# The first expert layer's two DRAM tables renumbered, partition first

## The chip, the cores and the metric

The kernel runs on one core of a Trainium2 chip. The metric is the device time of one execution in microseconds; the median of the runs shown is what counts. A profiled execution of the kernel before was taken beside them.

## What is computed

The reference is a stack of four post-norm layers over 2048 tokens of width 128 (two batches of 1024). Each layer is an attention of some kind, a layer norm, a feed-forward part and a layer norm. The feed-forward part of the first layer is the one that the change is in, a layer of eight experts that choose their tokens:

```python
xt = x.reshape(N, D)                                  # N = 2048, D = 128
scores = softmax(xt @ Wr, axis=-1)                    # 8 experts
G, idx = top_k(scores.T, k)                           # k = 512 tokens for each expert
X_in = xt[idx]
h = gelu(einsum('ekd,edh->ekh', X_in, W1) + b1[:, None, :])
X_e = einsum('ekh,ehd->ekd', h, W2) + b2[:, None, :]
out = zeros((N, D)).at[idx.reshape(-1)].add((G[..., None] * X_e).reshape(E * k, D))
```

The result is added to the layer's input and normalised. Then come a windowed attention with a quantised linear layer, a tree attention with a sign linear layer, and a graph attention with a second expert layer.

## The kernel before, in words

On the chip a token is a place (partition p, tile t): the tile `x` is [128, 16, 128], and token 128·t + p of the input stands in partition p, tile t. All matrix work is done on such tiles of 128 tokens. Five engines run their own instruction lists and meet at semaphores; the order on each is written by hand. SyncE (SP) issues the plain DMAs, GpSimd (POOL) the indirect ones.

The first expert layer is `chosen_experts`. Expert 0 is computed for all tokens ("dense"); experts 1 to 7 are computed for their 512 chosen tokens only. This document numbers these seven e = 0 to 6, as the code does. Their data pass through DRAM:

- `rows_d` (m_rows in the profile) is one table of 2048 rows of 136 numbers (544 bytes): a token's 128 normalised values and its 8 gates. SP writes it with four DMAs of x (L928) and one of the gates G (L930).
- VectorE and TensorE make seven lists of 512 token numbers (`slots`). The number of the token at place (p, t) is read from a table of constants, `c_index`, loaded into `index`. Only these lists know how rows are numbered.
- POOL gathers each expert's rows with four indirect DMAs of 128 rows (L955, `gather`), 28 in all.
- TensorE turns and multiplies them; VectorE weighs the result (L1270, `weigh`).
- POOL scatters each expert's 512 result rows of 512 bytes with four indirect DMAs (L962, `scatter`) into a table of the expert's own, `sums_d[e]` (m_sums in the profile), 2048 rows of 512 bytes. These seven tables were filled with zeros early in the kernel (L294, 28 DMAs).
- SP reads each table back whole (`read_back`). For e = 0 to 5 this is one DMA of 1 MB (L939); for e = 6 it is four DMAs of 256 KB, one for four tiles each (L943). VectorE adds the first six to `acc` (L1256, `add_fetched`), and the last one inside the next layer norm (L899, `join`), four tiles at a time. Between the two VectorE makes the scaled weights of a later stage (L1844 to L1866).

The order of the read-back on SP is set by these lines:

```python
for e in range(SPARSE):
    sp.wait_ge(scattered[e % 4], scatters(e) + 16 * ST)
    sp.wait_ge(summed, max(1, e - 2))
```

A read of table e is thus issued once all scatters of expert e have landed. POOL issues the 28 gathers first and then the 28 scatters, those of expert e once VectorE has weighed it. SP has nothing else to do in this stretch. After the read-back VectorE goes through the layer norm `ln1` four tiles at a time, and all later stages follow from it.

Of the kernel before, what the change touches and what calls it, by code (L numbers as in the profile page):

```python
# [808 lines left out]
def chosen_experts(nc, sb, sem, k, name, E, F, capacity, x, xT, x_ready, acc, G, G_ready, x16, x16_ready, x16_lower, early, w1_d, b1_d, w2_d, b2_d, index_d, bits_d,  # L809
# [97 lines left out]

        return fetches(e) + 16 * ST * (e // 4)

    rows = rows_d.rearrange("(t p) w -> p t w", p=128)  # L910
    sums = [d.rearrange("(t p) d -> p t d", p=128) for d in sums_d]

    def bc(a):
        return a.unsqueeze(1).broadcast_to([128, NT, E])
# [1778 lines left out]
def program(nc, a, out):  # L2693
    with ExitStack() as ctx:
# [70 lines left out]
        def routed(name, E, prefix, ln, biased):  # L2765
# [4 lines left out]
        r0 = routed("m0", 8, "L0_ffn_", ln0, False)  # L2770
        rows = nc.dram_tensor("m0_rows", (N, D + 8), FP32, kind="Internal").ap()
        m0 = chosen_experts(nc, sb, sem, k, "m0", 8, 512, max(4, -(-N * 2 // 8)), x, xT, ln0.x_ready, acc, r0.G, r0.G_ready, xs0.x16, xs0.chunk_ready, xs0.lower, early,
                            *first, a["c_index"], a["c_bits"], rows, sums, x_loaded, banks)
        ln1 = layer_norm(nc, sb, sem, k, "ln1", acc, m0.join, x, xT, banks[0:2])
# [120 lines left out]
```

## Time and profile before

| what | value |
|---|---|
| median of 3 runs | 1066.67 us (1066.54 to 1069.79) |
| the profiled execution, its own time | 1069.13 us |
| span of its trace, first to last instruction | 1067.3 us |
| TensorE busy in the span | 865.2 us, 81% |
| VectorE, ScalarE, GpSimd busy | 743.5, 615.7, 421.6 us |
| DRAM read and written | 23.43 MB and 11.34 MB |

The profiled execution has 1.8 us outside its span. It took 2.5 us more than the median of the runs, 0.23%. Busy times are averages over stages that have different limits. The stretch that the change touches is short: the last 28 scatters begin at 505 us and the layer norm behind them starts at about 560 us.

### The profile page before, as it was taken

To read this page: it belongs to the slowest core of one execution; us is meant where nothing else is said; L and a number is where in the kernel's file an instruction comes from. 1 tells how busy PE (TensorE), PEld (TensorE's weight loads), DVE (VectorE), ACT (ScalarE), POOL (GpSimd) and SP (SyncE) were. 2 spreads that over 40 slices of the span, in tenths; PEclk is the share of its full clock that TensorE was granted. 3 is DMA by queue.
4 is the path that set the end of the run, shared out by engine and by line. 5 is a ranking of instruction groups with operands and counts; after the bars stand their busy time and mean duration, and the time that the engine had idled before them with its cause. 6 is when DMAs were issued, how large, how long until landed. Compare 5 with 4: busy or idle time off the path is not lost.

```text
span 1067.3 us, 22508 instructions
## 1 busy us (share of the span) xinstructions
PE 865.2 (81%) x7640; PEld 630.7 (59%) x7640; DVE 743.5 (70%) x1814; ACT 615.7 (58%) x1145; POOL 421.6 (40%) x497
## 2 busy tenths in 40 slices
PE   5799999999999997787924767997454369999994
PEld 3587778788777886564612754333334337776763
DVE  4677777777777754767768857344656678888886
ACT  3565665666566655225706237885431647888885
POOL 2554455455445523156746030000621723353442
PEclk9899999999999996898965556999667569999998
DMA  6720000100000001211560000000000000001001
GB/s 197 249 88 22 1 20 0 35 0 0 0 0 0 1 2 42 65 33 42 161 185 0 1 1 1 2 2 2 0 0 1 9 12 13 29 20 29 20 10 40
DMA packets 37819, 35.55 MB, mean 33 GB/s; under 512 B 6568, under 2 KB 28544, under 8 KB 37760
## 3 DMA queue, kind: packets, MB, share of 16 engines
q1 hardware_dynamic: 35968, 31.00, 9.7%
q0 software_dynamic: 1792, 3.79, 1.3%
q8 instruction: 35, 0.57, 0.2%
q14 instruction: 24, 0.20, 0.1%
HBM read 23.43 MB, written 11.34 MB: 33 GB/s over the span
## 4 chain that ended last, share of the span: by engine, by line
PE 49%; DVE 19%; POOL 12%; ACT 9%; issue 7%; DMA 2%; POOLq 0%; SPq 0%; DVEq 0%; ACTq 0%
PE psum L495 9%; PE psum L467 5%; PE psum L1486 4%; PE psum L481 4%; PE psum L1498 4%; POOL m_w L1454 3%; ACT x L190 3%; PE psum L2210 3%; POOL m_sums L962 2%; PE psum L447 2%; ACT area L2325 2%; DVE a_nmax L650 2%; POOL area L695 2%; PE psum L442 2%; DVE area L642 2%
## 5 line engine op out<-in xcount | busy, mean ns | idle before, releaser
L579 ACT ACTIVATE area<-psum,a_nmax 128x128 f32<-128x128 f32 (+2 forms) x192 | 104.8, 581 | 110.6 <-DVE a_nmax L650 96.7
L495 PE MATMUL psum<-area 128*128 128x129 f32 x1152 | 157.4, 282 | 3.2 <-DVE acc L661 1.8
L695 POOL TENSOR_TENSOR area<-area 128x512 f32<-128x512 f32 x64 | 81.1, 1267 | 181.0 <-DVE area L643 180.9
L495 PEld LDWEIGHTS psum<-area 128*128 128x128 f32 x1152 | 138.6, 192 | 13.4 <-issue 3.9
L650 DVE TENSOR_REDUCE a_nmax<-psum 128x1 f32<-128x128 f32 (+7 forms) x128 | 97.0, 758 | 70.9 <-PE psum L470 68.9
L181 POOL TENSOR_TENSOR ln_rstd<-ln_var_eps,half_exponent 128x4 f32<-128x4 f32 (+2 forms) x38 | 40.1, 1055 | 219.8 <-DVE ln_var_eps L176 219.2
L467 PE MATMUL psum<-area 128*128 128x512 f16 (+3 forms) x576 | 115.9, 329 | 5.1 <-ACT area L551 3.6
L1582 DVE TENSOR_TENSOR area<-area 128x512 f16<-128x512 f32 x128 | 88.4, 732 | 27.4 <-ACT area L1553 24.2
L1486 PE MATMUL psum<-area 128*128 128x512 f16 x384 | 96.9, 390 | 6.7 <-POOL area L1460 4.3
L589 ACT ACTIVATE area<-psum 128x128 f32<-128x128 f32 (+2 forms) x192 | 87.0, 489 | 25.9 <-PE psum L481 25.9
L1547 ACT ACTIVATE area<-psum,m_b1T 128x512 f32<-128x512 f32 x128 | 85.3, 687 | 28.8 <-DVE area L1582 18.4
L1498 PEld LDWEIGHTS psum<-area 128*128 128x128 f16 x1536 | 91.0, 98 | 16.0 <-issue 1.3
L1498 PE MATMUL psum<-area 128*128 128x128 f16 x1536 | 96.1, 219 | 1.1 <-DVE acc L1596 1.1
L190 ACT ACTIVATE x<-acc,ln_shift,ln_rstd 128x128 f32<-128x128 f32 x112 | 45.7, 483 | 79.5 <-POOL ln_shift L185 79.5
L198 PE MATMUL psum<-ident,x 128*128 128x128 f32 x96 | 26.8, 434 | 77.7 <-ACT x L190 77.7
L481 PE MATMUL psum<-ident,area 128*128 128x128 f32 x576 | 85.2, 275 | 2.7 <-ACT area L579 0.7
L1454 POOL TENSOR_SCALAR m_w<-m_w 128x256 f32<-128x256 f32 x32 | 39.8, 1243 | 102.3 <-PE psum L1498 102.3
L467 PEld LDWEIGHTS psum<-area 128*128 128x128 f16 x576 | 55.2, 98 | 38.5 <-DVE area L643 3.7
L2325 ACT ACTIVATE area<-psum 128x1024 f32<-128x1024 f32 x72 | 69.8, 1021 | 13.9 <-PE psum L2210 12.7
L481 PEld LDWEIGHTS psum<-ident,area 128*128 128x128 f32 x576 | 65.8, 141 | 18.0 <-ACT area L589 7.8
L702 POOL TENSOR_TENSOR area<-area 128x512 f16<-128x512 f32 x64 | 73.9, 1157 | 0.4 <-ACT area L542 0.4
L1553 ACT ACTIVATE area<-area 128x512 f16<-128x512 f32 x128 | 72.9, 619 | 0.0
(322 smaller groups left out, 1697.4 us busy)
## 6 DMA issues: line engine op xcount, KB each, us to landing
m_sums<-area SPq DMA_DIRECT2D x28, 256.0 KB, 3.7
m_w<-L_ffn_W_in SPq DMA_DIRECT2D x32, 128.0 KB, 2.2
area<-L_ffn_W_in SPq DMA_DIRECT2D x15, 256.0 KB, 3.3
x<-L_attn_x_in SPq DMA_DIRECT2D x4, 256.0 KB, 4.4
m_rows<-x SPq DMA_DIRECT2D x4, 256.0 KB, 2.4
area<-m_sums SPq DMA_DIRECT2D x4, 256.0 KB, 5.6
out<-x SPq DMA_DIRECT2D x4, 256.0 KB, 2.3
area<-L_attn_w_aq_in SPq DMA_DIRECT2D x1, 512.0 KB, 6.3
```

Source lines behind the costliest of these rows:

```text
L467: last = nc.tensor.matmul(S[slot + half][:, 0:hi - lo], qT[:, qp, b, 128 * i:128 * i + 128], kT[:, kp, b, lo:hi], start=(qp + kp == 0), st ...
L481: last = nc.tensor.transpose(TR[no % 2][:, 128 * j:128 * j + 128], P[:, p % 2, 512 * g + 128 * j:512 * g + 128 * j + 128], k.ident[:, :])
L495: last = nc.tensor.matmul(o, PT[:, no % RING, j, :], vo[:, b, 4 * g + j, 0:129], start=(g == 0 and j == 0), stop=(4 * g + j == ORDER[p]))
L579: last = nc.scalar.activation(P[:, p % 2, 512 * hf:512 * hf + m], S[sl + hf][:, 0:m], ACT.Exp, bias=nmax[:, p % 2:p % 2 + 1])
L589: nc.scalar.activation(PT[:, no % RING, 0:m, :], TR[no % 2][:, 0:128 * m].rearrange("p (j q) -> p j q", j=m), ACT.Copy).then_inc(ptd, 1)
L650: nc.vector.reduce_max(nmax[:, p % 2:p % 2 + 1], pairs[p % 2][:, 0:128 * (ORDER[p] + 1)], AX.X, negate=True).then_inc(maxd, 1)
L695: nc.gpsimd.tensor_tensor(qk32[:, r % 2, :], t1[:, (r + 1) % 2, :], t2[:, (r + 1) % 2, :], ALU.add).then_inc(qk_sum, 1)
L1486: last = nc.tensor.matmul(U[n % 4], w1h[:, slot, wp, 128 * f:128 * f + 128], x16[:, xp, 512 * c:512 * c + 512], start=(wp + xp == 0), stop ...
L1498: last = nc.tensor.matmul(Y[l % 2][:, 128 * j:128 * j + 128], hT[:, l % 4, hp, f, 128 * j:128 * j + 128], w2h[:, slot, wp, 128 * f:128 * f ...
L1547: nc.scalar.activation(h32[:, n % 4, :], U[n % 4], ACT.Gelu, scale=1.0 / WS, bias=b1T[:, bass.ds(2 * FB * turn + FB * (l // 4) + f, 1)]).t ...
L1582: nc.vector.tensor_tensor(hT[:, l % 4, 1, f, :], h32[:, n % 4, :], hT[:, l % 4, 0, f, :], ALU.subtract).then_inc(low_done, 1)
L2325: nc.scalar.activation(P[:, i % RING, 2 * p:2 * p + 2, :].rearrange("p c n -> p (c n)"), triples[m % 3], ACT.Exp).then_inc(ed, 1)
```

## The change

The two DRAM tables get another row order. Before, the token at place (p, t) has row 128·t + p, so that the 16 rows of a partition lie 128 rows apart. After, it has row 16·p + t, so that the 16 rows of a partition lie next to each other. The constants from which the lists are made change with it. The number, the size and the order of all instructions and DMAs stay as they are, and so does what is computed; the DRAM addresses differ.

```diff
@@ -907,8 +907,8 @@
-    rows = rows_d.rearrange("(t p) w -> p t w", p=128)
-    sums = [d.rearrange("(t p) d -> p t d", p=128) for d in sums_d]
+    rows = rows_d.rearrange("(p t) w -> p t w", p=128)
+    sums = [d.rearrange("(p t) d -> p t d", p=128) for d in sums_d]
@@ -2878,7 +2878,7 @@
         "c_index": np.concatenate([np.tile(np.arange(128)[None, :], (128, 1)), np.tile(np.arange(4)[None, :], (128, 1)),
-                                   p + 128 * np.arange(16)[None, :]], axis=1).astype(np.float32),
+                                   16 * p + np.arange(16)[None, :]], axis=1).astype(np.float32),
```

In the read of a whole `sums` table (L939) a partition takes 16 pieces of 512 bytes before and one run of 8 KB after. In the reads of four tiles (L943) it takes four pieces of 512 bytes before and one run of 2 KB after. The writes of `rows` still consist of pieces of 512 bytes (x) and 32 bytes (G), since a row of that table is 544 bytes; a gather still takes rows of 544 bytes and a scatter rows of 512 bytes. The zero fill (L294) was laid out partition first already and is not touched.

## Rows read from the trace of the kernel before

**Rows 1.** The page's part 4: the chain that ended last, by engine.

```profile
PE 49%; DVE 19%; POOL 12%; ACT 9%; issue 7%; DMA 2%; POOLq 0%; SPq 0%; DVEq 0%; ACTq 0%
```

**Rows 2.** The chain of work, 536 to 580 us: start, us, what.

```profile
542.01 6.28 DMA m_sums<-area,m_slots
...
548.37 6.26 DMA area<-m_sums
...
554.72 2.50 DVE acc L1256 x4
...
559.89 0.70 DVE acc L899
```

**Rows 3.** Timeline of VectorE, 540 to 570 us: start, us, instruction [idle before].

```profile
540.85 2.49 DVE L1256 TENSOR_TENSOR acc<-acc,area 128x512 f32<-128x512 f32 x4
548.20 2.50 DVE L1256 TENSOR_TENSOR acc<-acc,area 128x512 f32<-128x512 f32 x4 [4.86 <-DMA area<-m_sums]
...
566.27 0.69 DVE L899 TENSOR_TENSOR acc<-acc,area 128x512 f32<-128x512 f32 x1
```

**Rows 4.** Waits of SP's queue, 400 to 600 us: total, times, longest.

```profile
SPq L939 <- DMA m_sums<-area,m_slots: 37.6, 5, 12.4
```

**Rows 5.** Timeline of SP: read e = 0, read e = 4, the four of e = 6.

```profile
513.06 0.80 SPq L939 DMA_DIRECT2D area<-m_sums  x1
...
541.67 0.67 SPq L939 DMA_DIRECT2D area<-m_sums  x1
...
549.39 4.24 SPq L943 DMA_DIRECT2D area<-m_sums  x4
```

**Rows 6.** Line L939: us from issue to landing of its six reads.

```profile
DMA to landing us min/median/max: 6.2/6.4/6.7
```

**Rows 7.** Timeline of POOL: last scatter of e = 0, 3, 5 and 6.

```profile
509.80 0.97 POOL L962 DMA_INDIRECT m_sums<-area,m_slots  x1 [0.30 <-issue]
...
528.91 1.48 POOL L962 DMA_INDIRECT m_sums<-area,m_slots  x1 [0.30 <-issue]
...
542.01 0.97 POOL L962 DMA_INDIRECT m_sums<-area,m_slots  x1 [0.30 <-issue]
...
547.12 0.97 POOL L962 DMA_INDIRECT m_sums<-area,m_slots  x1 [0.31 <-issue]
```

**Rows 8.** DMA, 543.2 to 546.6 us: packets, MB; queue 1 is SP's.

```profile
DMA packets 450, 0.92 MB, mean 271 GB/s; under 512 B 0, under 2 KB 0, under 8 KB 450
q1 hardware_dynamic: 450, 0.92, 96.6%
```

**Rows 9.** DMA, 546.6 to 548.4 us; queue 0 is POOL's.

```profile
q0 software_dynamic: 128, 0.26, 43.2%
```

**Rows 10.** DMA, 541.6 to 548.3 us: read e = 4; share of 16 engines.

```profile
q1 hardware_dynamic: 528, 1.05, 56.8%
```

**Rows 11.** DMA, 36 to 52 us: zero fill, 2 KB in each partition.

```profile
q1 hardware_dynamic: 3204, 5.85, 102.9%
```

**Rows 12.** DMA, 10 to 12.5 us: first loads, 4 KB in each partition.

```profile
q1 hardware_dynamic: 283, 1.03, 102.3%
```

**Rows 13.** Line L943: us from issue to landing of its four reads; tile m_rows, SP: the same.

```profile
DMA to landing us min/median/max: 5.3/5.6/6.1
...
DMA to landing us min/median/max: 2.4/2.4/3.0
```

**Rows 14.** Timeline of POOL and TensorE: gathers of e = 0 (first, fourth), and its turn.

```profile
462.59 1.25 POOL L955 DMA_INDIRECT area<-m_rows,m_slots  x1 [16.41 <-DVE m_slots L1220]
...
466.92 0.94 POOL L955 DMA_INDIRECT area<-m_rows,m_slots  x1 [0.30 <-issue]
...
476.32 0.63 PE L1078 MATMUL psum<-ident,area 128*128 128x128 f32 x4
```

**Rows 15.** Windows: us, busy (instructions) by engine, PEclk, DMA share, GB/s.

```profile
600.00:610.00 10.00, 8.05 (x39) 6.86 (x38) 6.38 (x20) 1.05 (x3) 0.98 (x2) 0.50 0.00 0
...
812.55:829.62 17.07, 9.07 (x69) 7.73 (x68) 11.61 (x49) 2.39 (x4) 6.56 (x8) 1.00 0.00 1
```

## The prediction

> **What bounds the kernel now.** I began with the page. The chain that ended last runs half over TensorE and leaves 2% of the span, some 21 us, to DMA [rows 1]. This change alters no instruction, only DRAM addresses, so it can pay only where a DMA is on that chain, and the next view was the chain around the first expert layer. There the reader is to see two long DMA pieces in a row: 6.28 us for the last scatter of e = 5 (to 548.29), then 6.26 us for the read of table e = 5 (548.37 to 554.62), and behind it VectorE's sum, the ten small instructions for the weights, and the first `join` at 559.89 [rows 2]. VectorE's own line agrees: it stood still 4.86 us before the sum of e = 4 and 4.02 us before that of e = 5 (548.20 + 2.50 to 554.72), each time for a read [rows 3].
>
> Next, SP's waits. Five of the reads waited for scatters, 37.6 us in all [rows 4]. The reads go out at 513.06 (e = 0), 541.67 (e = 4) and 548.37 (e = 5) [rows 2, 5], which is (548.37 - 513.06)/5 = 7.06 us from one to the next, while one takes 6.2 to 6.7 us to land [rows 6]. So a read goes out less than a microsecond after the one before it has landed, although nothing in the code makes it wait for that. The DMA windows show why. POOL had finished issuing the last scatter of e = 5 at 542.98 [rows 7]. From 543.2 to 546.6 all 450 packets are SP's, none is POOL's [rows 8]; then 128 packets of POOL's queue pass in the next 1.8 us [rows 9]. A scatter that is behind a read in flight waits until the read is through. The last scatter of e = 6 met no read: issued by 548.09, it released SP at 549.39, 1.3 us later [rows 5, 7]. For e = 5 it took 5.3 us. Reads and scatters therefore form one chain, read, scatter, read, and each of the six 1 MB reads is on it in full.
>
> The Trainium skill (DMA: Bandwidth & Descriptors, "Queues, rings and completion order") says that a DMA engine takes turns between queues packet by packet. By that rule the scatters would slip between the read's packets and only the last read's own gain would count. The windows do not show turns taken here.
>
> **The read.** Part by part, the one edit that touches something on the chain is the read of `sums`: 16 runs of 512 bytes become one run of 8 KB. A read of 1.05 MB keeps the 16 engines busy 56.8% of 6.7 us = 3.81 us [rows 10]. No row shows runs of 8 KB. The nearest are the zero fill, 2 KB runs with the same 8 KB from partition to partition, 102.9% of 16 us for 5.85 MB = 2.81 us per MB, 2.95 us for 1.05 MB [rows 11]; and the first loads, 4 KB runs from DRAM, 102.3% of 2.5 us for 1.03 MB, 2.61 us for 1.05 MB [rows 12]. The read is nearer to the loads, in direction and length. So it gains 0.86 us (as the fill) to 1.20 us (as the loads). Beside it, the 512-byte copies into m_rows land 256 KB in 2.4 us [rows 13]; a quarter of 3.81 is 0.95, which leaves 1.45 us fixed, while a read has 6.4 - 3.8 = 2.6 us outside its transfer. Some of that 1.1 us may be the start of 2048 pieces and go too; I count 0 to 0.3 of it. D, the gain of one read, is then 0.86 to 1.5 us, taken as 1.2.
>
> The skill's same page ("Specifications") gives 512 bytes as the shortest transfer at full rate. By that, D would be 0 and the sum 1066.7 us. Here the trace speaks against it, 3.81 against 2.61 us for the same bytes, but the loads read other data at another time, so it stays a rival.
>
> **What the reads then wait for.** With D = 1.2 the distance between reads falls to 7.06 - 1.2 = 5.86 us, and read e = 5 would go out at 513.06 + 5 x 5.86 = 542.4. That is before its scatters are even issued: POOL ends at 542.01 + 0.97 = 542.98 [rows 7], at a pace set by VectorE, TensorE and its own 0.97 + 0.30 us for one scatter, none of which changes. So something else is late next, the scatters themselves. Without a read in the way they land 1.3 us after POOL (e = 6); the first read went out at 513.06, 2.3 us after POOL's fourth scatter (509.80 + 0.97) [rows 5, 7]. I take 1.6, nearer to the scatter that is like these. Read e = 3 goes out at 528.91 + 1.48 + 1.6 = 532.0, read e = 5 at the later of 532.0 + 2 x 5.86 = 543.7 and 542.98 + 1.6 = 544.6. The two meet at D = 0.75; above this a faster read brings only its own landing. Read e = 5 lands at 544.6 + 6.26 - 1.2 = 549.65 instead of 554.62. Gain: 5.0 us. Bounds: D = 1.5 and 1.3 us give 549.05, 5.6 us; D = 0.86 and 2.3 us give 550.7, 3.9 us.
>
> **What is behind it.** The sum of e = 4 moves from 548.20 to about 543.9 and is done by 546.4, before 549.65. `join` follows the sum of e = 5 at the same 5.17 us, at 554.8 [rows 2]. It also needs the first read of e = 6. That goes out when the scatters of e = 6 have landed. These now meet read e = 5 (544.6 to about 549) instead, so they land at about 550 to 550.6, up to 1.2 us later than 549.39 [rows 5]. The four reads no longer stand behind the 1 MB read as they did, with 5.3 to 6.1 us to landing; a 256 KB copy alone has 2.4 us [rows 13]. 550.6 + 3 = 553.6 is before 554.8, with 1.2 us of cover; the other three joins come 2.1 us apart, to 566.27 [rows 3], and have more. If the cover is gone, the join comes at 550.6 + 6.1 = 556.7, gain 3.2 us.
>
> **The rest costs nothing.** The constants keep their size. The writes of `rows` keep their runs and go only farther apart; they land within 2.4 to 3.0 us [rows 13], and the first gather, at 462.59, had stood 16.41 us waiting for VectorE's list, not for them [rows 14]; behind them SP issues only loads of weights. The gathers read 544 bytes a row as before. Those of e = 0 are issued by 467.86 and first used at 476.32 [rows 14], 8 us of cover; later ones have more. The scatters write 512 bytes a row as before but 8 KB apart from partition to partition. The fill writes at that same distance at 2.81 us per MB [rows 11], so I count 0; a bound is 0.5 us on the landing behind POOL, which is inside the 1.3 to 2.3.
>
> **Sum.** The profiled execution took 1069.13 us, with a span of 1067.3; less 5.0 us it is 1064.1. The median of the runs is 2.5 us lower, so I set the same 5.0 us against it: 1061.7 us. The likeliest case's own range is 1061.1 to 1062.8. What a measurement can tell from no change is about 0.3%, 3.2 us: faster begins under 1063.5, slower over 1069.9.
>
> **The rivals.**
> - A (0.60), as above: 1061.7.
> - B (0.14), reads gain little, or the scatters do not follow them. For: POOL's queue may be held by something else than SP's data, since nothing in the code ties the two. With D = 0.3 the chain stays one of reads: 6 x 0.3 = 1.8 us, 1064.9. If only the last read counts, 1.2 us, 1065.5. Against: rows 8 and 9, and 0.86 us as the lesser of two rates.
> - C (0.08), reads do not quicken at all, 512-byte runs being full rate already: the change does nothing, 1066.7. Against: rows 10 to 12.
> - D+ and D-, TensorE's clock. The span behind 560 us is not rigid: the granted clock is 0.50 (1.2 GHz) of full speed from 600 to 610 us with TensorE busy 8.05 of 10, and 1.00 (2.4 GHz) in a stretch of 17.07 us from 812.55 [rows 15]. A start 5 us earlier can move such stretches. Where TensorE is on the chain 10 us at full clock are worth up to 8 us. D+ (0.05): one such stretch more, 3 us, 1058.7. D- (0.09): stretches are lost. To end slower it must cost 5.0 + 3.2 = 8.2 us, that is the 9.07 us of TensorE work of the stretch at 812 us nearly doubled: 1066.7 - 5.0 + 9.1 = 1070.8. Half of D- ends within 0.3%.
> - E (0.04), scattered writes 8 KB apart are slow and hold the chain. It decides only if the last scatter of e = 5 lands 9.6 us after POOL (542.98 to 552.6, where read e = 5 lands at 557.7, 3.1 us later than now) instead of 1.3. Now four scatters pass in 1.8 us [rows 9]. They would have to take about 10, five times longer: 1070. Against: the fill at that distance.
>
> **How the numbers follow.** Faster: A, D+ and a little of B, 0.66. Within 0.3%: B, C and half of D-, 0.25. Slower: the other half and E, 0.09. The range takes in A with the downstream clock, B and C: 1058.7 to 1066.8, which leaves out E, D- in the main and what is beyond D+.
>
> **What would show it.** Read e = 5 goes out at 544 to 545.5 and a 1 MB read lands in about 5.2 us, at 2.6 to 3.0 us of 16 engines' time. The reads from e = 2 on go out within 2.3 us of POOL's last scatter of their expert, so that SP waits for POOL and not for the read before. VectorE's two waits of 4.86 and 4.02 us change: the first all but goes (543.3 to 543.9), the second is some 3 us. The first join starts at about 554.8, and the layer norm 5 us earlier. I am wrong if a read's engine time stays at 3.8 us (C); if it falls and the reads still go out one landing apart (B); if the first join waits for a read of e = 6; if the scatters land later than 2.3 us after POOL with no read in flight (E); or if the 5 us are there at 560 us and not at the end (D).

## The result and the profile after

| | median | runs |
|---|---|---|
| before | 1068.3 us | 11 (1066.54 to 1070.16) |
| changed | 1066.16 us | 11 (1064.14 to 1067.37) |
| ratio | 0.9977 | 95% interval 0.9967 to 0.9987 |

The changed kernel is 0.23% faster, 2.5 us, with an interval of 1.4 to 3.5 us. The sign was forecast, the size was not: 5.0 us, and 1061.7 us where 1066.16 was measured. The three runs from which the forecast took its 1066.67 us lay 1.6 us under the median of the eleven. The profiled execution of the changed kernel has a span of 1064.9 us.

The chain around the layer, part by part. First the page's part 4 of the changed kernel, the chain by engine (DMA had 2% before, [rows 1]):

```profile
PE 50%; DVE 19%; POOL 12%; ACT 9%; issue 7%; DMA 1%; POOLq 0%; SPq 0%; DVEq 0%; ACTq 0%
```

Then its chain of waits from 536 to 580 us, as start, duration and what:

```profile
543.63 2.83 DMA m_sums<-area,m_slots
...
546.48 5.02 DMA area<-m_sums
...
556.77 0.69 DVE acc L899
```

These three answer to lines of [rows 2]. The last scatter of e = 5 now takes 2.83 us of the chain instead of 6.28, the read of table e = 5 5.02 instead of 6.26, and the first join starts at 556.77 instead of 559.89, 3.1 us sooner. The forecast had 554.8. VectorE's timeline shows the two waits for reads, 0.94 and 3.20 us; they were 4.86 and 4.02 [rows 3]:

```profile
545.89 2.50 DVE L1256 TENSOR_TENSOR acc<-acc,area 128x512 f32<-128x512 f32 x4 [0.94 <-DMA area<-m_sums]
551.59 2.50 DVE L1256 TENSOR_TENSOR acc<-acc,area 128x512 f32<-128x512 f32 x4 [3.20 <-DMA area<-m_sums]
```

The read itself, line L939 of the changed kernel: first the duration of its issue on SP in ns (min/median/max), then us from issue to landing, which was 6.4 [rows 6] (the landing of two of these six reads is recorded; in the other profiles of the changed kernel it is 4.9 to 5.3 us but for one of 7.0):

```profile
L939 SPq DMA_DIRECT2D area<-m_sums x6: 319/320/327, 512.0 to 546.5; - x6
...
DMA to landing us min/median/max: 5.0/5.0/5.0
```

One read gains 1.4 us, as the forecast's 0.86 to 1.5 had it, but from other places. The DMA view from 540.5 to 545.9 us holds read e = 4 whole:

```profile
q1 hardware_dynamic: 144, 1.05, 59.8%
```

That is 59.8% of 5.4 us = 3.23 us of the 16 engines, in 128 packets of 8 KB and 16 small ones, against 3.81 us and 528 packets before [rows 10]. The transfer of this read gains 0.58 us. The five other 1 MB reads of the same profile took 2.8 to 3.4 us of the engines, and the first five reads of the kernel before 3.5 to 4.0, so one read can stand 0.3 us off the mean of its kind. The other 0.8 us lie outside the transfer. About 0.5 us of them are in front of it: the first packet came 1.49 us behind the issue before and 0.99 now, while SP's issue itself took 0.67 us before [rows 5] and 0.32 now.

The scatters still stand behind a read in flight. In the changed kernel from 542.5 to 544.4 us:

```profile
DMA packets 81, 0.66 MB, mean 349 GB/s; under 512 B 0, under 2 KB 0, under 8 KB 0
...
q1 hardware_dynamic: 81, 0.66, 92.6%
```

All 81 packets are SP's, of 8 KB each, and none is POOL's, though POOL was issuing scatters. Read e = 4 had gone out at 540.51. POOL's fourth scatter of e = 5 was issued from 543.63 to 544.60:

```profile
540.51 0.32 SPq L939 DMA_DIRECT2D area<-m_sums  x1
```

```profile
512.44 0.97 POOL L962 DMA_INDIRECT m_sums<-area,m_slots  x1 [1.79 <-DVE area L1270]
...
543.63 0.97 POOL L962 DMA_INDIRECT m_sums<-area,m_slots  x1 [0.30 <-issue]
```

Two things differ from the forecast here. POOL ends the scatters of e = 5 at 544.60, not at 542.98 [rows 7], and read e = 5 goes out 1.88 us behind it, not 1.6. The first comes from TensorE. These are windows of equal length and place in both profiles, the kernel before and then the changed one (us; busy by engine PE, PEld, DVE, ACT, POOL; granted clock):

```profile
502.50:506.00 3.50, 3.50 (x22) 1.89 (x23) 2.80 (x7) 2.69 (x5) 2.19 (x3) 1.00 0.16 40
```

```profile
502.50:506.00 3.50, 3.50 (x9) 1.22 (x8) 2.03 (x6) 1.57 (x3) 2.19 (x3) 0.52 0.17 40
```

After TensorE had stood still for 2.07 us, up to 502.4, the granted clock was 0.52 in the second (near 1.2 GHz) and 1.00 in the first (2.4 GHz). The weighing of e = 1 ended 1.6 us later for it, and every scatter behind it too, as POOL's wait of 1.79 us at 512.44 shows. Nothing that the change touches had differed up to there except the addresses of the rows and of the gathers. Whether the fall is the change's work or chance had to be tried.

The second comes from read e = 4. POOL had issued the last scatter of that expert by 538.26, and the read went out only 2.24 us later, at 540.51. Read e = 5 followed it 5.97 us later. The last step is thus still one from read to read: a read's 5.0 us to landing and 1 us more for the scatters that stood behind it.

### The profile page after: what moved, and what is told of

The parts are those of the page before. It is cut to its first block, busy times and chain, and to the rows that moved or that the text cites. A ratio compares the mean times of both kernels' runs of the same rounds, so it can differ in the third digit from the quotient of the medians.

```text
span 1064.9 us, 22502 instructions
## 1 busy us (share of the span) xinstructions
PE 867.9 (81%) x7640; PEld 633.0 (59%) x7640; DVE 742.8 (70%) x1814; ACT 616.5 (58%) x1145; POOL 423.3 (40%) x497
## 4 chain that ended last, share of the span: by engine, by line
PE 50%; DVE 19%; POOL 12%; ACT 9%; issue 7%; DMA 1%; POOLq 0%; SPq 0%; DVEq 0%; ACTq 0%
PE psum L495 10%; PE psum L467 5%; PE psum L1486 4%; PE psum L481 4%; PE psum L1498 4%; POOL m_w L1454 3%; ACT x L190 3%; PE psum L2210 3%; POOL m_sums L962 3%; PE psum L447 2%; ACT area L2325 2%; DVE a_nmax L650 2%; POOL area L695 2%; PE psum L442 2%; DVE area L642 2%
```

## The experiments

All ratios are to the kernel before, run on the same chip. To compare executions whose earlier stages took different times, I count from the end of the first weighing (the fourth L1270) to the first join. It is 55.28 us in the profile before and 52.24 in the profile after; the forecast amounts to 50.3.

### Both kernels once more

The kernel before, unedited:

> The kernel before, once more. It shows how far one execution of it lies from another, above all the two things in which the two profiles differed beside the reads: when read e = 0 goes out behind POOL's fourth scatter (2.3 us in the profile of before, 1.3 us in that of after), and whether TensorE's clock falls for one stretch at about 502 us (not in the profile of before, but in that of after, where it put all scatters from e = 1 on 1.6 us later). Theory 1 (both are chance, and nothing of the change): ratio 1.000; read e = 5 goes out one chain of reads after read e = 0, 35.3 us, even if the clock falls at 502 us, since there the scatters have room. Theory 2 (the dip at 502 us comes from the change): it never shows here.

Measured 1.0000 (0.9988 to 1.0012). The changed kernel, unedited:

> The changed kernel, once more. Theory 1 (scatters set the last read; chance shifts them): ratio 0.9977 within 0.001; read e = 5 goes out 1.3 to 2.3 us behind POOL's last scatter of e = 5, wherever that is; if the clock does not fall at 502 us POOL ends at about 543 us and the first join starts at about 555.2, if it falls 544.6 and 556.8. Theory 2 (the change brings the dip): it shows again, and the first join starts at 556.8.

Measured 0.9973 (0.9962 to 0.9984), 1.7 to 4.1 us. Its clock had fallen again (0.62 from 499.5 to 504 us), the other's had not.

### Only the reads, only the lists

Only the reads renumbered:

```diff
 rows = rows_d.rearrange("(t p) w -> p t w", p=128)
-sums = [d.rearrange("(t p) d -> p t d", p=128) for d in sums_d]
+sums = [d.rearrange("(p t) d -> p t d", p=128) for d in sums_d]
```

> Only the reads of the sums tables take 8 KB runs; lists, gathers, scatters and the table of rows keep the old numbering. The kernel therefore adds rows to the wrong tokens. Theory 1 (the whole gain is the read's): as the changed kernel, ratio 0.9977, a read lands in 5.0 us. Rival (rows 8 KB apart make gathers or scatters slower and took back the missing half of the 5 us): faster than the changed kernel, 0.9955.

Measured 0.9963 (0.9950 to 0.9976); a read lands in 5.0 us. The changed kernel with only this edit taken back:

```diff
 rows = rows_d.rearrange("(p t) w -> p t w", p=128)
-sums = [d.rearrange("(p t) d -> p t d", p=128) for d in sums_d]
+sums = [d.rearrange("(t p) d -> p t d", p=128) for d in sums_d]
```

> Only lists, gathers, scatters and the table of rows get the new numbering; the reads of the sums tables keep pieces of 512 bytes, 64 KB apart. The kernel therefore adds rows to the wrong tokens. Theory 1: as the kernel before, ratio 1.000, a read lands in 6.4 us. Rival (scattered rows cost something): slower, 1.001 to 1.0025.

Measured 0.9991 (0.9975 to 1.0007). So the gain is the read's, and the scattered addresses of gathers and scatters cost nothing that these runs can tell. The intervals of f_read and of the changed kernel overlap widely; a cost of 1 us would not show. In f_read nothing differs from the kernel before until the first read at 512 us, and its clock fell too (0.53 from 502.5 to 506), which speaks for chance.

The profile of f_read also shows the scatter without a read in front of it. POOL took 2.16 us over the issue of the last scatter of e = 5, where the profile after has 0.97, and ended at 545.86. That is 4.97 us behind the issue of read e = 4 (540.89), about when a read lands. Read e = 5 then went out 1.29 us behind POOL.

The profile of f_lists brought something unasked. Its first join came 52.85 us behind the weighing, with reads as slow as before. In its chain of waits the scatter takes 2.51 us:

```profile
540.49 2.51 DMA m_sums<-area,m_slots
543.07 7.58 DMA area<-m_sums
```

Read e = 4 had gone out at 540.83, and POOL's last scatter of e = 5, issued by 541.46, still got in front of its packets. Read e = 5 then followed 2.2 us behind read e = 4 and took 7.58 us, since it stood behind it. So with slow reads too a scatter can pass if it comes early enough: POOL ended 0.63 us behind the issue of read e = 4 here, 1.31 us in the profile before (541.67 and 542.98, [rows 5, 7]), where it did not pass. The difference is worth about 2 us at the join, 52.85 against 55.28.

### Reads cut to a quarter

```diff
-sp.dma_start(fetched[e % 4], sums[e][:, :, :]).then_inc(early.loaded[e % 4], 16)
+sp.dma_start(fetched[e % 4][:, 0:4, :], sums[e][:, 0:4, :]).then_inc(early.loaded[e % 4], 16)
```

In the kernel before:

> The kernel before, but each of the reads of the tables e = 0 to 5 takes only the first four of the 16 tiles (256 KB for 1 MB), so that three quarters of these sums are left out. It takes the reads out of the chain. Theory (before, the reads are the chain; with shorter ones the scatters are): read e = 5 goes out 1.3 to 2.3 us behind POOL's last scatter of e = 5, at about 544.6 where POOL ends at 543, lands in about 3 us, the first join starts at about 553, 6.5 us earlier: ratio 0.993 to 0.995. Rival (what holds a scatter back is not the read in front of it): read e = 5 goes out where it did, only its own landing is shorter, 3.4 us: ratio 0.9965.

Measured 0.9931 (0.9911 to 0.9951). In the changed kernel:

> The changed kernel, but each of the reads of the tables e = 0 to 5 takes only the first four of the 16 tiles, so that three quarters of these sums are left out. Theory (in the changed kernel the scatters already set the last read): only the landing of the last read gets shorter, from 5.0 to about 2.7 us: 2.3 us faster than the changed kernel, ratio to before 0.995, the same as the kernel before with short reads to 0.5 us. Rival (reads still are the chain in the changed kernel): some 5 us faster than the changed kernel, 0.9925.

Measured 0.9940 (0.9924 to 0.9955). The two are alike, as the theory had it. From the changed kernel to a_short it is 3.5 to 4 us, where the theory had 2.3 and its rival 5, and the interval holds both. In the profile of a_short read to join is 2.0 us shorter than in the changed kernel (8.34 for 10.34), and POOL to read 1.0 us (1.31 for 2.33), which the theory had left out. The chain of b_short, 540 to 556 us:

```profile
541.88 2.24 DMA m_sums<-area,m_slots
544.13 2.71 DMA area<-m_sums
```

POOL ended at 542.84, and the read went out 1.29 us later (a_short: 1.31), against 5.39 us in the kernel before with POOL's end at nearly the same time. Nothing but the length of the reads was changed. This shows that it is the read in flight that holds the scatter, and what a scatter takes when none is.

The profile of b_short shows one thing more that holds a scatter. Read e = 2 went out at 525.86, 2.98 us behind POOL's last scatter of that expert (522.88), though read e = 1 had landed at 520.07; read e = 4 went out 2.38 us behind POOL, with read e = 3 landed 2.1 us before POOL's end. From 522.9 to 525.8 us the DMA view has one packet of 16 KB of a queue that is neither SP's nor POOL's, which the profile calls instruction:

```profile
q8 instruction: 1, 0.02, 2.1%
```

It kept one of the 16 engines for 0.98 us, up to 524.80, while the other 15 had finished their share of the scatter, and the scatter's last packet, of 4 bytes, came right behind it. Such a packet passes three times in this stretch in all 18 profiles, from 0.5 us before to 3.5 us behind POOL's last scatters of e = 0, e = 2 and e = 4. In the profile after, the third ends at 539.43, and read e = 4 goes out 1.08 us later. Where the packet falls into a landing, the read comes 1.0 to 1.3 us behind its end. It stands behind the 2.3 us of read e = 0 too, from which the forecast took its upper bound: there the packet ended at 511.80 and the read went out at 513.06. In the six profiles of the two unedited kernels in which read e = 0 went out 1.3 us behind POOL, the packet began at the earliest 0.3 us before the read.

### VectorE's dense sums spread

```diff
-        for q in range(CHUNKS):
-            add_dense(q)
         for e in range(1, SPARSE):
             lower(e, 0)
             lower(e, 1)
             if e + 1 < SPARSE:
                 x_lower(e + 1)
+            if e < 3:
+                add_dense(2 * e - 2)
             for f in range(2, FB):
                 lower(e, f)
             weigh(e - 1)
+            if e < 3:
+                add_dense(2 * e - 1)
```

In the kernel before:

> The kernel before, but VectorE's four sums of the dense expert are spread between its steps for e = 1 and 2 and no longer stand in one piece of about 5 us in front of them. Now TensorE stands still 2.07 us there, and the clock can fall. The scatters from e = 1 on then come some 2 us earlier. Theory (before, the scatters have 3 to 4 us of room behind the reads): no gain, ratio 0.999 to 1.000. Rival (the scatters' pace sets both kernels): 2 us faster, 0.998.

Measured 0.9958 (0.9943 to 0.9974), 4.5 us faster. My expectation was wrong, and the rival's 2 us too. POOL's timeline of this kernel tells one reason, beside the same stretch of the kernel before:

```profile
499.78 1.78 POOL L955 DMA_INDIRECT area<-m_rows,m_slots  x1 [0.31 <-issue]
501.86 1.00 POOL L962 DMA_INDIRECT m_sums<-area,m_slots  x1 [0.30 <-issue]
```

```profile
499.32 3.27 POOL L955 DMA_INDIRECT area<-m_rows,m_slots  x1 [0.30 <-issue]
...
505.39 1.37 POOL L962 DMA_INDIRECT m_sums<-area,m_slots  x1 [1.00 <-issue]
```

The first scatter starts at 501.86 instead of 505.39. One gather took 3.27 us in the kernel before, and the longest here takes 1.78 us. How the order on VectorE does this is not shown: the long gather began in the last 1.2 us of the block of sums (496.28 to 500.56) and ran 2.0 us past it, while two gathers that lay wholly inside the block took 0.94 us each. The chain begins with the first scatter, so all of it moved 3.7 us forward (read e = 0 at 509.36 instead of 513.06). I had priced the edit only by TensorE's standstill. In this profile, too, the last scatter of e = 5 got in front of read e = 4. In the changed kernel:

> The changed kernel with the same edit of VectorE's order. Theory (in the changed kernel the last read waits for the scatters, and these for TensorE and VectorE; three of three profiles with fast reads had TensorE's clock fall at about 502 us, 1.6 us lost): it gains the 2.07 us of TensorE's standstill and, where the clock fell, up to 1.6 us more: 2 to 3.5 us faster than the changed kernel, ratio to before 0.994 to 0.9955; POOL's last scatter of e = 5 ends 2 to 3.5 us sooner behind the first weighing. Rival (the chain of reads still has some 1 us to give): no more than 1 us faster than the changed kernel.

Measured 0.9931 (0.9912 to 0.9950). That is 0.0046 under 0.9977, 4.9 us rather than 2 to 3.5. The first reason holds here too: the first scatter starts at 502.25 instead of 505.32, and the first join at 553.05 instead of 556.77. The second does not: POOL ended 3.50 us behind the issue of read e = 4, and read e = 5 went out 2.52 us behind POOL. With this edit on both sides, the renumbering brings 0.9931 against 0.9958, about 0.27% again, but the two intervals overlap a little.

### Six more profiles, to separate chance from change

Each is one execution of an unedited kernel. First:

> The kernel before, one more look, to count two chances: does the clock fall at about 502 us (so far 0 of 2 profiles of this kernel, 5 of 8 over all kernels that are alike up to there), and does the last scatter of e = 5 get in front of read e = 4 (0 of 2 here, 1 of 3 with slow reads)? Where neither, the first join starts 55 us behind the first weighing; where the scatter gets in front, 52.9.

> The changed kernel, one more look. If the dip at 502 us is chance, it may be missing here; then POOL's last scatter of e = 5 ends 38.4 us behind the first weighing instead of 40.0 and the first join starts 50.7 behind it instead of 52.3. If the dip is the change's own, 40.0 and 52.3 again.

Then, since the two disagreed with the theory that the fall belongs to the changed kernel, two more of each:

> The kernel before, one more look. Theory: three kinds of execution, by chance. Without a fall of the clock at 502 us the first join starts 55 us behind the first weighing, with it 57; where the last scatter of e = 5 gets in front of read e = 4, 53 to 55. Rival: other values than these, which would mean that something else sets it.

> The changed kernel, one more look. Theory: without a fall of the clock at 502 us 51.9 us from the first weighing to the first join, with it 52.2 to 52.6; read e = 5 goes out 1.3 us behind POOL where no read is in flight and up to 3 us where read e = 4 still is. Rival: 50.2 us, read e = 5 always 1.6 us behind POOL, as forecast.

> The kernel before, a last look: 55, 57, or 53 to 55 us from the first weighing to the first join, as above.

> The changed kernel, a last look: 51.9 or 52.2 to 52.6 us from the first weighing to the first join, as above.

All profiles of the two kernels, in us. "POOL" is the end of POOL's fourth scatter of e = 5, "read" the issue of read e = 5, "weighing" the end of the first:

| kernel, profile | clock fell at about 502 | weighing to POOL | POOL to read | read to join | weighing to join | join to end |
|---|---|---|---|---|---|---|
| before | no | 38.37 | 5.39 | 11.52 | 55.28 | 507.42 |
| b_again | no | 38.38 | 5.06 | 11.45 | 54.89 | 508.33 |
| b_look | yes | 39.99 | 4.77 | 12.34 | 57.10 | 507.83 |
| b_look2 | yes | 40.06 | 4.43 | 11.38 | 55.87 | 508.04 |
| b_look3 | yes | 40.00 | 5.37 | 11.58 | 56.95 | 506.72 |
| after | yes | 40.07 | 1.88 | 10.29 | 52.24 | 508.16 |
| a_again | yes | 39.92 | 2.35 | 10.26 | 52.53 | 507.54 |
| a_look | no | 38.38 | 2.96 | 10.56 | 51.90 | 507.45 |
| a_look2 | no | 38.38 | 2.17 | 10.15 | 50.70 | 505.88 |
| a_look3 | yes | 40.07 | 2.31 | 10.42 | 52.80 | 507.94 |

For the clock, here is the window of b_look (kernel before) and then that of a_look (changed kernel):

```profile
502.50:506.00 3.50, 3.31 (x8) 1.20 (x9) 2.33 (x7) 1.24 (x2) 2.19 (x3) 0.51 0.16 40
```

```profile
500.50:505.00 4.50, 3.58 (x23) 2.00 (x24) 3.74 (x9) 2.74 (x5) 3.19 (x3) 1.00 0.13 31
```

The fall is not the change's work, as far as ten profiles tell. It shows in three of five profiles of either kernel, and costs both the same 1.6 us up to POOL's end and 1.2 to 1.6 at the join. The forecast was made from a profile without it and met one with it. That it costs the kernel before as much was not expected: the scatters were to have room behind the reads, with 35.3 us from read e = 0 to read e = 5 even so, and b_look has 37.3. There reads e = 0 and e = 1 go out 1.34 and 1.39 us behind POOL, so the chain of reads begins only behind them. Without the fall the changed kernel has 51.90 and 50.70 us to the join, where 50.7 and then 51.9 had been expected. Set against each other kind by kind, the join gains 3.8 us without the fall (55.1 to 51.3) and 4.1 us with it (56.6 to 52.5), 4.0 us over all. Of these, 2.7 come from POOL to read (means 5.0 and 2.3) and 1.3 from read to join (means 11.65 and 10.34).

The same profiles tell what sets read e = 5 in the changed kernel. Read e = 4 goes out 2.24 to 3.02 us behind POOL's last scatter of its expert (mean 2.62), held by the 16 KB packet, and read e = 5 goes out 5.97 to 6.29 us behind read e = 4 (mean 6.05), though POOL's end lies anywhere from 3.3 to 4.1 us behind that read. POOL needs 6.34 us from the one expert's last scatter to the next one's, and 2.62 + 6.05 - 6.34 = 2.33 us is the mean of POOL to read.

### A faster version

The weights of the next stage in the wait for read e = 5. The lines that take them out of their old place are left out here:

```diff
         for e in range(SPARSE - 4, SPARSE - 1):
+            if e == SPARSE - 2:
+                s.before_last_sum(dve)
             add_fetched(e)
```

> The changed kernel, with VectorE's scaled weights (L1844 to L1866, 2.7 us) made while it waits for the read of table e = 5, not between that sum and the first join. Theory: the join would start 2.7 us sooner, at 554.1 in the profile of the changed kernel, but the first read of e = 6 lands at 555.2 there, so it gains 1.5 us: ratio to before 0.9955 to 0.9965. Rival (the reads of e = 6 already hold the join in the changed kernel): no gain, 0.9975.

Measured 0.9944 (0.9926 to 0.9963), a little more than expected. Read to join is 8.74 us where the changed kernel has 10.3, which is the 1.5 us. The chain of waits shows what holds the join now, the first read of e = 6:

```profile
550.28 2.99 DMA area<-m_sums
553.37 0.70 DVE acc L899
```

With both edits of VectorE's order, and read e = 5 in four pieces with a semaphore each. VectorE then waits for one piece at a time; those lines are left out:

```diff
-            if e < SPARSE - 1:
+            if e < SPARSE - 2:
                 sp.dma_start(fetched[e % 4], sums[e][:, :, :]).then_inc(early.loaded[e % 4], 16)
+            elif e == SPARSE - 2:
+                for c in range(NCH):
+                    ts = slice(4 * c, 4 * c + 4)
+                    sp.dma_start(fetched[e % 4][:, ts, :], sums[e][:, ts, :]).then_inc(part[c][0], 16)
```

> All together: the changed kernel, the dense sums spread, the weights made in the wait, and the read of e = 5 in four pieces of 256 KB each added as it lands. Theory: the sum of e = 5 no longer holds the join, the first read of e = 6 does; in the profile with the dense sums spread that is at about 551.8 instead of 553.05: 1.3 us more than that kernel, ratio to before 0.991 to 0.9925.

Measured 0.9906 (0.9886 to 0.9927), 10.0 us faster than before, where 0.991 to 0.9925 had been expected. Its median is the lowest of all, though its interval overlaps that of a_dense_late.

## Why the prediction was wrong in size

- **What bounds the stretch.** Right: the chain read, scatter, read. The windows in which no packet of POOL's passed stood behind it, and b_short shows it: with short reads the wait falls from 5.39 to 1.29 us. Not for the first reads in every execution, though: where the clock fell, reads e = 0 and e = 1 went out 1.3 to 1.4 us behind POOL and waited for no read. The packet-by-packet turns of the Trainium skill (DMA: Bandwidth & Descriptors, "Queues, rings and completion order") would have let the scatters through. The trace still does not agree: 81 packets in 1.9 us, none of them POOL's.
- **The gain of one read.** 1.2 us forecast, 1.4 measured. The transfer's gain was over-sized, 0.58 us in the read compared for 0.86 to 1.20, because neither nearest row was a read of 8 KB runs: 3.23 us for 1.05 MB (2.8 to 3.4 over six reads) against 2.95 and 2.61. What lies outside it was under-sized, 0.8 us for 0 to 0.3. The Trainium skill's 512 bytes for full rate (same page, "Specifications") did not decide here: 3.81 us became 3.23.
- **What the reads then wait for.** This step failed. The forecast let read e = 5 go out 1.6 us behind POOL, as if no read were in flight. It took 1.6 us behind POOL for read e = 3 and the chain's 5.86 us from there on, and left read e = 4 out. That read goes out 2.6 us behind POOL on average, a 16 KB packet being in the scatter's way, and read e = 5 follows it 6.05 us later. In the profile after, read e = 4 goes out at 540.51 and lands 5 us later; the scatter, issued by 544.60, falls into its last microsecond before landing. So the reads, and not POOL, still set read e = 5. The five profiles have 1.9 to 3.0 us from POOL to read, mean 2.3 for the forecast's 1.6, and read e = 2, which was to go out within 2.3 us of POOL, has 3.4 in the profile after. That is 0.7 us. Another 0.4 is the kernel before, 5.39 in the profile and 5.0 on average. These two make the 5.0 us at the join the 4.0 that the ten profiles show.
- **The scatters' pace.** Taken as fixed, at 542.98. It has two values in the ten profiles, 38.4 and 40.0 us from the first weighing to POOL's end, set apart by a fall of the clock behind TensorE's standstill of 2 us; f_read and a_short have a third, 41.2, by one scatter whose issue took 2.16 us. D- had placed such falls only behind 560 us, while one in front of it was 1.6 of the 2.0 us by which the first join of the profile after missed the forecast. It does not change the mean gain, since it hits both kernels alike.
- **Behind the chain.** Right: the sum of e = 4 started at 545.89 and was done in time, `join` followed the sum of e = 5 at 5.18 us, and the reads of e = 6 landed in 3.1 to 4.2 us and held nothing. Gathers, scatters and writes cost nothing measurable (f_lists, f_read).
- **The absolute time.** The median of three runs, from which the 5.0 us were taken off, was 1.6 us lower than that of eleven.

**What stays open.** Of the 2.5 us by which the gain fell short, the steps above give 1.0; the larger part, 1.5 us, is not explained. The join gains 4.0 us in the profiles, and from join to end the two kernels take the same (means 507.7 and 507.4). The timed runs show 2.5 and 2.9 us, with intervals up to 3.5 and 4.1. The ten profiled executions are no fair sample of them: their spans differ by 6.2 us on average (1069.0 and 1062.7), of which 2.0 us lie in front of the first weighing already, where the granted clock was 0.75 in the profile before (412.0 to 462.6 us) and 0.81 in the profile after (412.4 to 461.6). Part of the difference may be executions of the kernel before in which the scatter gets in front of the read, as it did in f_lists, whose twelve runs spread from 1063.7 to 1071.7 us. None of the five profiles of the kernel before was one, so this is argued and not shown.

## What to carry to other kernels

Where two chains take turns (read, scatter, read), a faster link gains once for each pass only until the other chain is reached. Then place the single transfers against each other, every one of them, not their average distances, since what a transfer meets in flight decides. An allowance taken from two examples (1.3 and 2.3 us here) deserves the question why the two differ: here it was a packet of another queue, which came back at the read that counted. Before taking a difference between two profiles for the change's work, look for the first instruction that differs: here 1.6 us came from a stretch that is the same in both kernels, and only repeated profiles told.

## What was not expected of the hardware

- A read of 1 MB in 128 runs of 8 KB went in packets of 8 KB and took 3.23 us of the 16 engines (2.8 to 3.4 over the six reads of the profile), not less per byte than the loads with 4 KB (2.61 us for the same bytes, [rows 12]).
- The same read in 2048 pieces of 512 bytes costs about 0.8 us more outside its transfer than in 128 runs, some 0.5 us of it before the first packet.
- One packet of 16 KB of the instruction queue, on one of the 16 engines for 0.9 to 1.6 us, puts off the landing of a scatter of 64 KB, and with it the read that waits for it, by up to 2.1 us (3.4 us behind POOL instead of 1.3).
- The issue of a gather or scatter, 0.94 to 1.5 us in the profiles of the two kernels, took POOL 3.3 us once in each of them, beside the end of VectorE's block of 16 sums and the steps behind it. With the sums spread the longest gather took 1.78 us in the kernel before and 1.90 in the changed one. What holds POOL there is not shown.
